# Two groups of record scatters moved from the state update to the stage of normalization and router

## The chip, the cores and the metric

One core of a Trainium2 chip runs the whole program: two graph layers and two feed-forward layers over 3125 nodes. The metric is the device time of one execution in microseconds (us); a kernel's time is the median of its timed runs.

## The reference, cut to what matters

```python
edge_index = jnp.stack([src, dst])
x = x + _L0_gnn_ref(_layernorm(x), edge_index, edge_attr_64, ...)   # messages, sum by node, gated state update
x = x + _L0_ffn_ref(_layernorm(x)[None], ...)[0]                    # router, 2 of 8 experts for each node
x = x + _L1_gnn_ref(_layernorm(x), W, a_src, a_dst, bias, edge_index)  # attention over the edges of each target
x = x + _L1_ffn_ref(_layernorm(x)[None], ...)[0]                    # shared and expert MLPs
```

There are 3125 nodes of 256 numbers and 53125 edges. The first graph layer sums messages by one end of the edge, the second (the attention) by the other end, the target. All weights and data are f32.

## The kernel before, in words

The nodes lie in 25 tiles of 125 (`NT`, `T`), so VectorE and TensorE go over a stage in 25 steps. For the attention the edges must be sorted by the tile of their target. The kernel works out a position for each edge early on (`dst_pos`) and later writes a small record of 8 bytes for each edge to that row of a table in memory, `recs2`: the node's place in its tile and the number of the source. The attention reads this table in order, some 900 us later.

The writing is done by `scatter_records`. It takes the edges in groups: 26 groups (`EC // G` = 416 / 16), each of 16 indirect DMAs issued by GpSimd, each DMA writing 128 records of one per partition. Ahead of a group's DMAs stand three small copies on GpSimd, which build the records and positions in one of two buffers. The copies of a group wait until the buffer's last group has landed; at the end GpSimd waits until all has landed.

The program is a row of stages (`phase`). Within a stage each engine runs its own stream of instructions, and several functions may put work in one stage when they get the same `side`. A stage is over when every engine has come to its end, and the next begins for all at once. So a function placed in a stage costs nothing as long as its engine ends before the slowest. `pipelined` turns a number of steps into a loop of two at a time (`U=2`) with steps ahead of it and behind it written out; when fewer than two turns of the loop would be left, everything is written out.

The stages around the change are, in order:

- the state update: `gru_phase` (TensorE, VectorE, ScalarE), `fill_tokens` (seven DMAs of blanks from SyncE) and groups 0 to 8 of `scatter_records` under the name `sg_`
- `normalize`, `router_phase` (VectorE normalizes, takes statistics again, then TensorE turns and multiplies tile by tile, then VectorE picks two experts) and `load_experts` (16 weight DMAs on SyncE); GpSimd has nothing here
- `dispatch`, which works out a slot for each node
- `send_tokens` (GpSimd scatters) and `shift_biases` (TensorE)
- `expert_phase`, with groups 9 to 25 of `scatter_records` under the name `sd_`
- `combine_phase`, then the second `normalize` with `attention_rows`, and so on to `attention_phase`, which reads `recs2`

Of the kernel before, what the change touches and what calls it, by code (L numbers as in the profile page):

```python
# [20 lines left out]
EC = 416  # L21
PADS = B * EC - E
G = 16
EARLY = 9
REC = EA + 2

EB = (E + (B - 1) * NT) // B
# [13 lines left out]
def pipelined(eng, n, stages, U=2, row=None):  # L41

    most = max(st[0] for st in stages)
    first, end = (most + 2 * U - 1) // U, n // U
    if end - first < 2:
        first = end = (n + most + U - 1) // U
    looking = [(st[0], st[2]) for st in stages if len(st) > 2]  # L50
    back = max((lag for lag, _ in looking), default=0)
    back += -back % 4
    ahead = U - min((lag for lag, _ in looking), default=0)

    def numbers(start, count):
        if not looking or count <= 0:
            return []
        return eng.bass.values_load_multi_w_load_instructions(
            row[0:1, bass.ds(start, count)], engines=[eng.engine], min_val=0, max_val=looking[0][1],
            skip_runtime_bounds_check_because="dispatch has clamped every number of the row to 0..J-1")[1]  # L60

    def peeled(k):
        start = max(U * k - back, 0)
        found = numbers(start, min(U * k + ahead, n) - start)
        for s in range(U * k, min(U * k + U, n + most)):
            for lag, fn, *top in stages:
                if 0 <= s - lag < n:
                    fn((s - lag) // U, (s - lag) % U, *([found[s - lag - start]] if top else []))

    for k in range(first):  # L70
        peeled(k)
    if end > first:
        with eng.Fori(first, end) as k:
            found = numbers(k * U - back, back + ahead)
            for par in range(U):
                for lag, fn, *top in stages:
                    fn(k + (par - lag) // U, (par - lag) % U, *([found[back + par - lag]] if top else []))
        for k in range(end, (n + most + U - 1) // U):
            peeled(k)
# [7 lines left out]
def after(eng, sem, count):  # L87

    if not isinstance(count, int) or count > 0:
        eng.wait_ge(sem, count)  # L90
# [38 lines left out]
@contextmanager  # L129
def phase(nc, shared=None):  # L130

    if shared is not None:
        yield shared
    else:
        with ExitStack() as ctx:
            yield Pool_(nc, ctx, ExitStack())
# [203 lines left out]
def scatter_records(nc, m, name, recs, pos_i, local, other_i, attrs, shared=None, first=0, last=EC // G):  # L340

    W = recs.shape[1]
    groups = last - first
    with phase(nc, shared) as a:
        rec = [a.sb(f"{name}rec{b}", [B, G, W]) for b in range(2)]
        pos = [a.sb(f"{name}pos{b}", [B, G], I32) for b in range(2)]
        attr_in = [a.sem(f"{name}attr_in{b}") for b in range(2)]
        built = a.sem(name + "built")  # L350
        sent = m.indirect_sems(2)
        block = a.block()

        if attrs is not None:
            view = attrs.rearrange("(p c) a -> p c a", p=B)

            @block.sync
            def _(sp):
                def load(k, b):
                    after(sp, sent[b], 16 * G * k)  # L360
                    sp.dma_start(rec[b][:, :, 0:EA], view[:, bass.ds((first + 2 * k + b) * G, G), :]).then_inc(attr_in[b], 16)
                pipelined(sp, groups, [(0, load)])

        @block.gpsimd
        def _(pool):
            def build(k, b):
                c = bass.ds((first + 2 * k + b) * G, G)
                after(pool, sent[b], 16 * G * k)
                pool.sem_inc(m.tick, 1)
                nc.gpsimd.tensor_copy(rec[b][:, :, W - 2], local[:, c])  # L370
                nc.gpsimd.tensor_copy(rec[b][:, :, W - 1].bitcast(I32), other_i[:, c])
                nc.gpsimd.tensor_copy(pos[b][:, :], pos_i[:, c]).then_inc(built, 1)

            def scatter(k, b):
                pool.wait_ge(built, 2 * k + b + 1)
                if attrs is not None:
                    pool.wait_ge(attr_in[b], 16 * (k + 1))
                pool.sem_inc(m.tick, 1)
                for g in range(G):
                    nc.gpsimd.indirect_dma_start(  # L380
                        out=recs, out_offset=bass.IndirectOffsetOnAxis(ap=pos[b][:, g:g + 1].bitcast(U32), axis=0),
                        in_=rec[b][:, g, :], in_offset=None).then_inc(sent[b], 16)
            pipelined(pool, groups, [(1, scatter), (0, build)])
            for b in range(2):
                pool.wait_ge(sent[b], 16 * G * ((groups + 1 - b) // 2))
# [463 lines left out]
def load_experts(nc, m, w1, w2, shared=None):  # L849

    with phase(nc, shared) as a:
        block = a.block()

        @block.sync
        def _(sp):
            for e in range(NEX):
                sp.dma_start(m.w1s[:, 2 * e:2 * e + 2, :], w1[e].rearrange("(k p) h -> p k h", p=B)).then_inc(m.weights_in, 16)
                sp.dma_start(m.w2s[:, 8 * e:8 * e + 8, :], w2[e].rearrange("(j p) d -> p j d", p=B)).then_inc(m.weights_in, 16)
# [108 lines left out]
def fill_tokens(nc, m, tokens, shared=None):  # L967

    per = MB * B // B
    some = 8  # L970
    with phase(nc, shared) as a:
        blank = a.sb("t_blank", [B, some, D])
        cleared, filled = a.sem("t_cleared"), a.sem("t_filled")
        block = a.block()
        view = tokens.rearrange("(p r) c -> p r c", p=B)

        @block.gpsimd
        def _(pool):
            nc.gpsimd.memset(blank[:, :, :], 0.0).then_inc(cleared, 1)

        @block.sync
        def _(sp):
            sp.wait_ge(cleared, 1)
            with sp.Fori(0, per // some) as i:
                sp.dma_start(view[:, bass.ds(i * some, some), :], blank[:, :, :]).then_inc(filled, 16)
            sp.wait_ge(filled, 16 * (per // some))
# [1069 lines left out]
def build(nc, io):  # L2056
    m = Mem()
    Pool_.last = None
    with ExitStack() as ctx:
# [20 lines left out]
        with ExitStack() as first:  # L2080
# [37 lines left out]
            with phase(nc) as side:  # L2118
                gru_phase(nc, m, side)
                fill_tokens(nc, m, io["tokens"], side)  # L2120
                scatter_records(nc, m, "sg_", io["recs2"], m.dst_pos, m.dst_local, m.src_i, None, side, 0, EARLY)
        with ExitStack() as moe:
            c = Pool_(nc, moe)
            m.expert = c.sb("expert", [T, 2 * NT])
            m.weight = c.sb("weight", [T, 2 * NT])
            m.slot = c.sb("slot", [T, 2 * NT], I32)
            m.block_expert = c.sb("block_expert", [1, MB], I32)
            m.b1s = c.sb("b1s", [B, NEX * 8])
            m.w1s = c.sb("w1s", [B, NEX * 2, HID])
            m.w2s = c.sb("w2s", [B, NEX * 8, D])  # L2130
            with ExitStack() as inner:
                d = Pool_(nc, inner)
                m.ln = d.sb("ln", [T, NT, D])
                m.mv = d.sb("mv", [T, NT, 2])
                m.rstd = d.sb("rstd", [T, NT])
                with phase(nc) as side:
                    normed = normalize(nc, m, "l1_", m.ln, side)
                    router_phase(nc, m, io["L0_ffn_Wr"], io["L0_ffn_br"], normed, side)
                    load_experts(nc, m, io["L0_ffn_W1"], io["L0_ffn_W2"], side)
                dispatch(nc, m, "dm_", m.expert[:, :], T, 2 * NT, NEX, 1, MB, m.slot[:, :], None,  # L2140
                         io["expert_dram"], m.block_expert[:, :], B)
                with phase(nc) as side:
                    send_tokens(nc, m, io["tokens"], side)
                    shift_biases(nc, m, io["ln_b_cols"], io["b1_cols"], side)
            with phase(nc) as side:
                expert_phase(nc, m, io["tokens"], io["answers"], io["ln_g_cols"], io["b2_row"], side)
                scatter_records(nc, m, "sd_", io["recs2"], m.dst_pos, m.dst_local, m.src_i, None, side, EARLY)
            combine_phase(nc, m, io["answers"])
        m.ln = a.sb("ln2", [T, NT, D])
        m.mlp = [a.sb(name, shape) for name, shape in (  # L2150
# [78 lines left out]
```

## Time and profile before

| | |
|---|---|
| median of 3 timed runs | 2975.66 us (2973.4 to 2978.98) |
| the profiled execution, its time | 2979.39 us |
| its span, first to last instruction | 2977.5 us |
| mean granted TensorE clock | 0.863 |
| busy share: TensorE, VectorE, ScalarE, GpSimd | 65%, 59%, 33%, 64% |

The busy shares are means over stages with different limits, and none of them is near 100%. Which engine sets the pace has to be read stage by stage. Times in the rows below count from the start of the span.

### The profile page before, as it was taken

The numbers are of one execution on the slowest core, as the hardware profiler recorded it, in microseconds if no ns is written. First come the engines' busy times: TensorE is split into PE (matmuls) and PEld (weight loads), VectorE is DVE, ScalarE is ACT, GpSimd is POOL, SyncE is SP. The second block draws the span as 40 slices with busy tenths as digits, with TensorE's granted clock in tenths as the row PEclk, the third lists the DMA queues.
The fourth block names the chain that finished last, engine by engine and source line by source line (L and its number), as shares of the span: only waits on it lengthen the run. The fifth ranks groups of instructions, "written<-read, shape, count | busy, mean of one in ns | idle before, by whom it ended". The sixth has DMA issues, their size and how long they took to land. (4 is left out here: it accounts for less than half of the span.)

```text
span 2977.5 us, 53318 instructions
## 1 busy us (share of the span) xinstructions
PE 1940.8 (65%) x10366; PEld 1546.1 (52%) x10367; DVE 1753.1 (59%) x5814; ACT 993.0 (33%) x3238; POOL 1896.0 (64%) x2013
## 2 busy tenths in 40 slices
PE   0015000089999999998365999990556676666787
PEld 0002000077878778665365999990345554555455
DVE  8728860067777777567331222224768887888556
ACT  0001000055555555433201333330334454544442
POOL 3767777767766666477157777737367777777320
PEclk9998555599999999999557999995779899988799
DMA  6244222144444444500622111113244444446100
GB/s 243 49 102 94 56 49 56 42 125 129 121 116 118 115 116 115 158 1 1 226 58 63 37 38 38 36 32 77 61 98 106 106 106 105 106 105 126 14 14 30
DMA packets 336233, 252.06 MB, mean 85 GB/s; under 512 B 252811, under 2 KB 291907, under 8 KB 333682
## 3 DMA queue, kind: packets, MB, share of 16 engines
q0 software_dynamic: 82816, 146.48, 19.1%
q1 hardware_dynamic: 245456, 97.32, 12.8%
q10 hardware_dynamic: 7842, 7.06, 0.8%
q14 instruction: 91, 0.75, 0.1%
q8 instruction: 28, 0.46, 0.1%
HBM read 189.45 MB, written 60.54 MB: 84 GB/s over the span
## 5 line engine op out<-in xcount | busy, mean ns | idle before, releaser
L1372 POOL DMA_INDIRECT sb_a_got<-scratch_table,sb_a_rec x464 | 449.7, 969 | 176.3 <-issue 121.3
L558 POOL DMA_INDIRECT sb_m_got<-scratch_b_table,sb_m_rec x440 | 419.1, 952 | 198.0 <-DVE sb_m_msg L581 92.6
L1925 POOL DMA_INDIRECT scratch_recs<-sb_rec,sb_ss_pos x384 | 370.6, 965 | 131.2 <-issue 119.3
L1491 PE MATMUL ps_a_po<-sb_a_got,sb_a_probT 128*125 128x258 f32 x928 | 291.5, 442 | 180.0 <-issue 120.2
L380 POOL DMA_INDIRECT scratch_recs<-sb_sd_rec,sb_sd_pos x272 | 272.0, 1000 | 95.3 <-issue 81.5
L1491 PEld LDWEIGHTS ps_a_po<-sb_a_got,sb_a_probT 128*125 128x125 f32 x928 | 178.0, 213 | 232.0 <-issue 162.0
L642 PE MATMUL ps_m_seg<-sb_m_msg,sb_m_oh 128*125 128x257 f32 x880 | 263.6, 381 | 17.8 <-issue 17.4
L632 PE MATMUL ps_m_pre<-sb_w1c,sb_m_attrT 128*128 128x256 f32 x880 | 262.9, 380 | 0.3 <-ACT sb_m_ohT L606 0.3
L624 PE MATMUL ps_m_pt<-sb_ident,sb_m_attr 128*128 128x128 f32 x220 | 60.6, 276 | 300.5 <-issue 300.5
L581 DVE TENSOR_TENSOR sb_m_msg<-ps_m_pre,sb_m_got 128x256 f32<-128x256 f32 x440 | 186.7, 424 | 104.0 <-PE ps_m_pre L634 101.6
L587 DVE TENSOR_TENSOR sb_acc<-sb_acc,ps_m_seg 125x257 f32 x440 | 186.1, 423 | 68.8 <-issue 39.4
L634 PE MATMUL ps_m_pre<-sb_a,sb_m_ohT 125*128 x1320 | 217.6, 272 | 0.0
L1117 PEld LDWEIGHTS ps_e_ph<-sb_e_tokT,sb_e_wg 128*128 128x128 f32 x1792 | 212.5, 195 | 8.3 <-ACT sb_e_tokT L1139 5.5
L1117 PE MATMUL ps_e_ph<-sb_e_tokT,sb_e_wg 128*128 128x128 f32 x1792 | 213.0, 278 | 4.9 <-ACT sb_e_tokT L1139 3.7
L1456 ACT ACTIVATE sb_a_score<-sb_a_score,sb_a_top 125x256 f32<-125x256 f32 x232 | 117.8, 508 | 278.0 <-DVE sb_peak L1425 220.5
L1146 ACT ACTIVATE sb_e_hid<-ps_e_ph,sb_b1s 128x128 f32<-128x128 f32 x448 | 121.9, 383 | 265.2 <-PE ps_e_ph L1117 265.2
L1168 DVE TENSOR_TENSOR sb_e_ans<-ps_e_py,sb_e_b 128x256 f32<-128x256 f32 x56 | 23.8, 425 | 311.1 <-PE ps_e_py L1127 311.1
L1127 PE MATMUL ps_e_py<-sb_w2s,sb_e_hid 128*128 x896 | 202.5, 379 | 0.0
L611 ACT ACTIVATE sb_m_msg<-sb_m_msg 128x256 f32<-128x256 f32 x440 | 185.5, 422 | 46.6 <-DVE sb_m_msg L581 31.4
L624 PEld LDWEIGHTS ps_m_pt<-sb_ident,sb_m_attr 128*128 128x128 f32 x220 | 31.1, 141 | 303.4 <-issue 300.6
L632 PEld LDWEIGHTS ps_m_pre<-sb_w1c,sb_m_attrT 128*128 128x128 f32 x880 | 167.0, 190 | 25.6 <-ACT sb_m_ohT L606 0.6
L598 ACT COPY sb_m_attr<-sb_m_rec 128x128 f32<-128x128 f32 x220 | 68.5, 311 | 324.7 <-DMA sb_m_rec<-scratch_recs 324.7
(330 smaller groups left out, 4566.4 us busy)
## 6 DMA issues: line engine op xcount, KB each, us to landing
scratch_recs<-sb_fs_blank SPq DMA_DIRECT2D x11, 1320.0 KB, 16.5
sb_m_rec<-scratch_recs SPq DMA_DIRECT2D x220, 66.0 KB
sb_rec<-in_edge_attr SPq DMA_DIRECT2D x26, 512.0 KB
sb_w1s<-in_L_ffn_W SPq DMA_DIRECT2D x8, 1024.0 KB, 12.9
sb_w2s<-in_L_ffn_W SPq DMA_DIRECT2D x8, 1024.0 KB, 11.6
sb_a_got<-scratch_table,sb_a_rec POOLq DMA_INDIRECT x464
scratch_tokens<-sb_t_blank SPq DMA_DIRECT2D x7, 1024.0 KB
sb_e_tok<-scratch_tokens SPq DMA_DIRECT2D x56, 128.0 KB, 2.0
```

Source lines behind the costliest of these rows:

```text
L380: nc.gpsimd.indirect_dma_start(out=recs, out_offset=bass.IndirectOffsetOnAxis(ap=pos[b][:, g:g + 1].bitcast(U32), axis=0), in_=rec[b][:, g ...
L558: nc.gpsimd.indirect_dma_start(out=got[b][:, :], out_offset=None, in_=b_table, in_offset=bass.IndirectOffsetOnAxis(ap=rec[b // 2][:, b % 2 ...
L581: nc.vector.tensor_tensor(msg[b % 4][:, 0:D], p_pre[b % 2][:, 0:D], got[b][:, :], ALU.add).then_inc(added, 1)
L587: nc.vector.tensor_tensor(tile_of(m.acc, t), tile_of(m.acc, t), p_seg[b % 2][:, 0:D + 1], ALU.add).then_inc(taken, 1)
L632: nc.tensor.matmul(p_pre[b % 2][:, 0:D], attrT[b // 2 % 2][:, :], w[:, b % 2, :], start=True, stop=False)
L634: last = nc.tensor.matmul(p_pre[b % 2][:, 0:D], ohT[b % 4][:, :], tile_of(m.a, t)[:, i * D:(i + 1) * D], start=False, stop=(i == 2))
L642: nc.tensor.matmul(p_seg[b % 2][:, 0:D + 1], oh[b][:, :], msg[b % 4][:, :], start=True, stop=True).then_inc(summed, 1)
L1117: last = nc.tensor.matmul(p_h[b][j // 4][:, (j % 4) * B:(j % 4 + 1) * B], wg[b][:, i, j * B:(j + 1) * B], tokT[b][:, i, :], start=(i == 0) ...
L1127: last = nc.tensor.matmul(p_y[b][:, 0:D], hid[b][:, j, :], tile_of(w2s, e * 8 + j), start=(j == 0), stop=(j == 7))
L1372: nc.gpsimd.indirect_dma_start(out=got[b][:, h, :], out_offset=None, in_=table, in_offset=bass.IndirectOffsetOnAxis(ap=rec[b][:, h, 1:2].b ...
L1491: last = nc.tensor.matmul(p_o[b % 2][:, 0:HC], probT[b % 4][:, h * T:(h + 1) * T], got[b][:, h, :], start=(h == 0), stop=(h == 1))
L1925: nc.gpsimd.indirect_dma_start(out=recs, out_offset=bass.IndirectOffsetOnAxis(ap=at.bitcast(U32), axis=0), in_=rec[b][:, g, :], in_offset= ...
```

## The change

One constant becomes two: `EARLY` falls from 9 to 7 and `MIDDLE` is 9. The state update keeps groups 0 to 6. Groups 7 and 8 are scattered by a new call, `se_`, in the stage of normalization and router. The experts' stage keeps groups 9 to 25.

```diff
-EARLY = 9
+EARLY, MIDDLE = 7, 9
...
                     load_experts(nc, m, io["L0_ffn_W1"], io["L0_ffn_W2"], side)
+                    scatter_records(nc, m, "se_", io["recs2"], m.dst_pos, m.dst_local, m.src_i, None, side, EARLY,
+                                    MIDDLE)
...
                 expert_phase(nc, m, io["tokens"], io["answers"], io["ln_g_cols"], io["b2_row"], side)
-                scatter_records(nc, m, "sd_", io["recs2"], m.dst_pos, m.dst_local, m.src_i, None, side, EARLY)
+                scatter_records(nc, m, "sd_", io["recs2"], m.dst_pos, m.dst_local, m.src_i, None, side, MIDDLE)
```

On GpSimd before, this is the end of the update's stream: the loop's last rows, the last two groups, the branch that ends the stage (L135), and then at once the scatters of the sent tokens (L1010 and on).

```order
L73 REGISTER_ALU
L73 COMPARE_AND_BRANCH
L380 DMA scratch_recs<-sb_sg_rec,sb_sg_pos 59808x2 x16
L370 COPY sb_sg_rec<-sb_dst_local 128x16
L371 COPY sb_sg_rec<-sb_src_i 128x16
L372 COPY sb_sg_pos<-sb_dst_pos 128x16
L380 DMA scratch_recs<-sb_sg_rec,sb_sg_pos 59808x2 x16
L135 UNCONDITIONAL_BRANCH
L1010 UNCONDITIONAL_BRANCH
```

On GpSimd in the changed kernel, between the end of the update and the sent tokens, stand the two moved groups (`sb_se_rec` and `sb_se_pos` are their buffers).

```order
L135 UNCONDITIONAL_BRANCH
L364 UNCONDITIONAL_BRANCH
L370 COPY sb_se_rec<-sb_dst_local 128x16
L371 COPY sb_se_rec<-sb_src_i 128x16
L372 COPY sb_se_pos<-sb_dst_pos 128x16
L380 DMA scratch_recs<-sb_se_rec,sb_se_pos 59808x2 x16
L370 COPY sb_se_rec<-sb_dst_local 128x16
L371 COPY sb_se_rec<-sb_src_i 128x16
L372 COPY sb_se_pos<-sb_dst_pos 128x16
L380 DMA scratch_recs<-sb_se_rec,sb_se_pos 59808x2 x16
L135 UNCONDITIONAL_BRANCH
L1010 UNCONDITIONAL_BRANCH
```

GpSimd's stream gained 32 DMAs and 6 copies in a stage where it had none, and the update's stream lost as many; its loop is gone as well, and its seven groups are written out one after the other.

On TensorE, at the start of the dispatch, the semaphores of the stage before are cleared (L125), ahead of the dispatch's first matmul.

```order
 L135 UNCONDITIONAL_BRANCH
 L122 UNCONDITIONAL_BRANCH
-L125 ISA x17
+L125 ISA x20
 L268 UNCONDITIONAL_BRANCH
 L271 MATMUL ps_dm_p_before<-sb_dm_count,sb_upper 125x8
```

Three more are cleared there, those of the new call.

## Rows read from the trace of the kernel before

**Rows 1.** Windows: core, busy time and count by engine, clock, DMA share, GB/s
```profile
core 0: us, PE busy (x) PEld busy (x) DVE busy (x) ACT busy (x) POOL busy (x), PEclk, DMA share, GB/s
1434.93:1493.56 58.63, 29.44 (x150) 28.98 (x150) 30.46 (x153) 20.93 (x55) 0.00 (x0) 0.50 0.78 287
1232.00:1412.60 180.60, 171.02 (x650) 108.39 (x650) 118.25 (x275) 63.12 (x149) 134.56 (x158) 0.97 0.13 42
1412.60:1434.93 22.33, 0.00 (x0) 0.00 (x0) 0.02 (x1) 0.00 (x0) 13.84 (x15) 0.50 0.02 1
```

**Rows 2.** Timeline, end of the update: start us, duration us, engine, line
```profile
1412.19 0.43 DVE L821 BATCH_NORM_STATS2 sb_stats<-sb_x 125x6 f32<-125x256 f32 x1
...
1429.74 0.96 POOL L380 DMA_INDIRECT scratch_recs<-sb_sg_rec,sb_sg_pos  x1 [0.30 <-issue]
1434.93 0.39 SPq L885 DMA_DIRECT2D sb_r_w<-in_L_ffn_Wr  x1
```

**Rows 3.** Timeline of GpSimd in the update: first scatters of groups 1 and 2, last of group 7
```profile
1233.53 1.04 POOL L380 DMA_INDIRECT scratch_recs<-sb_sg_rec,sb_sg_pos  x1 [0.87 <-POOL sb_sg_pos L372]
...
1254.84 0.98 POOL L380 DMA_INDIRECT scratch_recs<-sb_sg_rec,sb_sg_pos  x1 [0.81 <-POOL sb_sg_pos L372]
...
1384.68 0.97 POOL L380 DMA_INDIRECT scratch_recs<-sb_sg_rec,sb_sg_pos  x1 [0.30 <-issue]
```

**Rows 4.** Scatters and DMA rate from 1230 to 1256 us, in 40 slices
```profile
GB/s 0 0 0 0 0 403 403 403 403 403 403 403 403 380 416 328 379 391 379 353 329 378 405 403 392 316 405 379 367 354 303 378 405 379 217 67 13 2 0 0
...
L380 POOL DMA_INDIRECT scratch_recs<-sb_sg_rec,sb_sg_pos x17: 957/962/1037, 1233.5 to 1254.8; - x17
...
DMA to landing us min/median/max: 2.1/2.1/2.1
```

**Rows 5.** Timeline where the second normalize follows the combine
```profile
2097.14 0.43 DVE L1212 BATCH_NORM_STATS2 sb_stats<-sb_x 125x6 f32<-125x256 f32 x1
2097.84 0.40 SPq L1237 DMA_DIRECT2D sb_h_w<-in_wg  x1
```

**Rows 6.** Timeline of VectorE in normalization and router, and its end
```profile
1438.08 8.44 DVE L840 TENSOR_SCALAR sb_ln<-sb_x,sb_l_mv,sb_l_rstd  x25 [0.43 <-DVE sb_l_rstd L404]
1446.86 8.26 DVE L394 BATCH_NORM_STATS2 sb_r_stats<-sb_ln  x25 [0.34 <-DVE sb_ln L840]
...
1493.56 0.07 DVE L225 MEMSET sb_dm_one<- 128x8 f32 x1 [0.56 <-PEq L135]
```

**Rows 7.** Timeline at the start of the experts' stage
```profile
1591.28 0.33 SPq L1080 DMA_DIRECT2D sb_e_gain<-in_ln_g_cols  x1
...
1592.70 1.01 POOL L380 DMA_INDIRECT scratch_recs<-sb_sd_rec,sb_sd_pos  x1 [0.85 <-POOL sb_sd_pos L372]
```

**Rows 8.** DMA from 1435 to 1500 us: rate, and weight loads' landing
```profile
GB/s 6 37 290 382 385 420 413 379 413 418 381 403 418 389 393 425 395 387 424 400 384 418 411 382 409 421 381 361 16 0 0 0 0 0 0 0 5 0 0 0
...
sb_w1s<-in_L_ffn_W SPq DMA_DIRECT2D x8, 1024.0 KB, 12.9
```

**Rows 9.** TensorE's longest waits from 1430 to 1600 us; bias shift's start
```profile
PE ps_dm_p_before L271 <- DVE sb_dm_count L236: 8.7, 1, 8.7
...
1512.57 54.77 PE L1044 MATMUL ps_b_pb<-sb_b_shift,sb_w1s 128*128 128x1 f32 x256 [15.51 <-DMA sb_b1s<-in_b_cols]
```

**Rows 10.** Instructions: duration ns min/median/max, first and last start
```profile
L1006 DVE TENSOR_SCALAR sb_t_xn<-sb_ln,sb_mv,sb_rstd x25: 401/412/460, 1510.5 to 1575.0; 125x256 f32 x20, 125x256 f32<-125x256 f32 x5
...
L840 DVE TENSOR_SCALAR sb_ln<-sb_x,sb_l_mv,sb_l_rstd x50: 403/408/415, 1438.1 to 2109.0; - x50
...
L1160 DVE TENSOR_SCALAR sb_e_wg<-sb_w1s,sb_e_gain x104: 733/746/978, 1597.1 to 1966.8; 128x1024 f32 x104
...
L1160 DVE TENSOR_SCALAR sb_e_wg<-sb_w1s,sb_e_gain x6: 744/746/749, 1980.6 to 1995.7; 128x1024 f32 x6
...
L380 POOL DMA_INDIRECT scratch_recs<-sb_sd_rec,sb_sd_pos x272: 957/962/1484, 1592.7 to 1966.4; - x136
```

**Rows 11.** Windows, one at the end of the update (columns of rows 1)
```profile
1409.00:1410.00 1.00, 0.00 (x0) 0.00 (x0) 0.84 (x2) 0.10 (x1) 0.86 (x4) 0.50 0.01 0
```

## The prediction

> **What bounds the kernel now.** I read the views in this order. The windows first, to see the stretch that the change touches, then the timeline at its two ends, then the rows of the scatters and of the work that will run beside them.
>
> The kernel is a row of stages, and each ends when all engines have come to its end. So a stage costs what its slowest engine takes, and only that. The windows [rows 1] show three stretches. In the state update (1232 to 1412.6 us) TensorE is busy 171 of 180.6 us: it sets the pace there, and GpSimd sends scatters beside it. Then comes a stretch of 22.33 us in which TensorE, VectorE and ScalarE do nothing (VectorE 0.02 us) and only GpSimd works (13.84 us). Then comes the stage of normalization and router (58.63 us), in which GpSimd does nothing at all (x0).
>
> The timeline [rows 2] shows the same with its instructions. VectorE's last one of the update, the statistics of the last tile, starts at 1412.19 and takes 0.43, so it ends at 1412.62. GpSimd's 144th scatter starts at 1429.74 and ends at 1430.70. Its data must land, and only then does the next stage begin: SyncE's first load of it starts at 1434.93. VectorE waited all that time. So in this place the path to the end runs through GpSimd's scatters, not through the update.
>
> **The change part by part.** The 26 groups of 16 scatters are split 9 and 17 before, and 7, 2 and 17 after. The third part is the same nine to twenty-five as before; nothing is added or removed in number. What moves is two groups: 32 scatters and 6 small copies.
>
> *Term 1, the end of the update.* The seventh group's last scatter starts at 1384.68 and is done at 1385.65 [rows 3]. With seven groups GpSimd is through there, and with the 4.23 us that lie between the end of its last scatter and the next stage (1430.70 to 1434.93 [rows 2]) it is out of the way at about 1390. That is 22.7 us before VectorE ends. The loop over the middle groups also becomes straight code, since seven groups are too few for it. The straight groups before are no slower: the first starts at 1233.53, the second at 1254.84, which is 21.31 us [rows 3], while all nine groups together take 1429.74 - 1233.53 = 196.2 us for 143 steps, 1.372 each, or 21.95 for a group. The blank rows of the token buffer, which SyncE also sends in this stage, are gone by about 1254: the rate falls from 379 to 13 GB/s there [rows 4]. So what ends last now is VectorE at 1412.62.
>
> How soon does the next stage start when VectorE ends last? The same normalize code follows VectorE's statistics a second time, after the combine: they start at 2097.14 and end at 2097.57, and SyncE's first load of the next stage starts at 2097.84 [rows 5]. That is 0.27 us. So the stage starts at 1412.62 + 0.27 = 1412.89 in place of 1434.93: **22.04 us less**. The other boundary where no transfer is waited for, router to dispatch, has VectorE idle for 0.56 us [rows 6]; with this one the gain is 21.75.
>
> *Term 2, does GpSimd now hold up normalization and router?* Call the start of that stage t0. It lasts 58.6 us (1434.93 to 1493.56 [rows 6]), all of it a chain of VectorE and the router. GpSimd's clock in it: in the expert stage the first load stands at 1591.28 and the first scatter at 1592.70, so 1.42 us after the start [rows 7]. One group later is 21.3 us [rows 3]. Fifteen more steps of a scatter and its gap, 0.96 + 0.30 = 1.26 us [rows 2], are 18.9, and the last takes 0.96. The last scatter is issued by t0 + 42.6. With the 4.23 us of landing and release it ends at t0 + 46.8. Slack to 58.6: 11.8 us. The cover is VectorE's and the router's chain; if it were gone each scatter would cost its 1.26. No scatter of the second group waits for the first, since each has a buffer of its own. **Cost 0.**
>
> *Term 3, the loads beside them.* This stage also loads 16 MB of expert weights, mostly at 380 to 425 GB/s until about 1480, which is t0 + 46 [rows 8]. A weight transfer takes 12.9 us to land there. The nearest row for a scatter under such a load is the start of the update, where 7 MB of blanks go out at about 400 GB/s: the 17 scatters there keep their 962 ns and land in 2.1 us [rows 4]. I take 2.1. The upper bound is the weights' own 12.9: that puts GpSimd's end at 46.8 + 10.8 = t0 + 57.6, still inside 58.6. In the other direction the scatters could slow the weights. In the 22.33 us in which nothing else moves they take a DMA share of 0.02 [rows 1]; over 43 us that is 0.9 us. The first to wait for the weights is the shift of the biases, in the stage after the dispatch; TensorE starts it at 1512.57 [rows 9], t0 + 77.6, some 32 us after they are in. Cost 0.
>
> *Term 4, VectorE beside GpSimd.* VectorE's first 22 us of the stage lie on the path: 25 normalizing instructions in 8.44 us and 25 statistics in 8.26 [rows 6], now with scatters beside them. The nearest rows: the sent tokens' normalizing instruction, same shape, runs with scatters beside it at 401/412/460 ns against 403/408/415 for this one with none [rows 10]. The experts' weighting runs beside them at 733/746/978 ns, and at 744/746/749 when GpSimd has stopped [rows 10]. So the median moves by 4 ns at most; 50 instructions by 4 ns are 0.2 us. Bounds: 0, and 50 by the largest excess seen (978 - 746 = 232 ns), 11.6 us. I take 0.3, since the medians carry it. In the other direction the 272 scatters beside the experts' weighting have a median of 962 and a longest of 1484 ns [rows 10]; between their first and last start (1592.7 to 1966.4) one takes 373.7/271 = 1.379 us on average, against the 1.372 in the update. GpSimd loses next to nothing.
>
> A rule of the Trainium skill, in SBUF — State Buffer, section "SBUF: two separate sides", says that VectorE and GpSimd share a pair of SBUF ports as an exclusive lock, so that a two-port VectorE instruction and the writing of descriptors shut each other out for a whole instruction. By that rule these two streams should take turns, and the update's gain could be spent here. The medians above speak against a large price; its result is the fourth rival below.
>
> *Term 5, the rest.* TensorE clears 20 semaphores instead of 17 at the start of the dispatch, in a wait of 8.7 us for VectorE [rows 9]. TensorE's granted clock stands at 0.50, its lower level of 1.2 GHz, in the window from 1409 to 1410, in which it has no matmul left [rows 11], and its next work waits for VectorE's 20.2 us (1434.93 to 1455.12 [rows 2, 6]) of the next stage. With the stage 22 us earlier it still starts after the fall, and runs the router at 0.50 as now. Both cost 0. The expert stage has the same 17 groups, whose last starts at 1966.4 while the experts' own work runs on to 1995.7 and beyond [rows 10]; nothing changes there.
>
> **Sum.** -22.04 + 0.3 = -21.7 us. The profiled execution took 2979.39, 3.7 us over the median of the three timed ones; 2979.39 - 21.7 = 2957.7 on its own scale. On the scale of the median 2975.66 - 21.7 = **2954.0 us**. The three timed runs spread over 5.6 us, so less than 0.2% (6 us) can't be told from no change.
>
> **The rivals.**
> 1. *GpSimd ends the router's stage.* If each of the 32 scatters took the longest 1.484 in place of 0.962, they would need 16.7 us more and the stage would end at t0 + 63.5: 4.9 us lost, 2959. With the slow landing of 12.9 on top it is t0 + 74.3: 15.7 lost, 2970. For it: VectorE is busy 16.7 of 17.0 us from 1438.08 on [rows 6], denser than beside the experts. Against: 11.8 us of slack, and no row with both.
> 2. *VectorE is slowed.* 50 instructions by 232 ns: 2954 - 0.3 + 11.6 = 2965. For it: the one at 978. Against: the medians.
> 3. *The change does not shorten the update*, because straight code or another end holds the stage. It would be 2975.7. Against: the seventh group ends 27 us before VectorE does, and nothing else is seen alive in the 22.33 us.
> 4. *Slower.* VectorE's normalizing and statistics each wait out a whole scatter, 0.96 us. The first stands 3.15 us into the stage (1438.08 - 1434.93), when two scatters have gone; 30 remain, 28.8 us. 2954 + 28.8 = 2982.8, 0.24% slower. It needs 0.93 us per scatter to be measurably slower ((21.7 + 6)/30), and 0.72 to eat the gain. That is the mechanism of the skill's rule above. Against: the longest excess seen is 0.23.
>
> **How the numbers follow.** Forecast 0.80; rival 1 0.07; rival 2 0.06; rival 3 0.04; rival 4 0.03. The predicted time is that of the forecast. Its own range is 2954 plus or minus 5 for the spread of runs and the boundary (0.27 to 0.57); that holds about 0.8 with half of rival 1's first price inside. I give 2948 to 2963, which takes in rival 1 without the slow landing and stops short of rival 2's bound. Faster by over 0.2% means under 2969.7: forecast, rival 2 and most of rival 1, 0.92. Within 0.2%: rival 3 and the rest of rival 1, 0.05. Slower 0.03.
>
> **What the changed profile would show.** Term 1: 112 scatters in the update, the last at about 1384; the next stage's first load 0.2 to 0.6 us after VectorE's last statistics; the window with only GpSimd gone. Term 2: 32 scatters in the router's stage, the last issued by about t0 + 42.6, and VectorE's dispatch starting at t0 + 58.6 to 59. Term 3: landing of 2 to 4 us for them, weights in by t0 + 47. Term 4: the 25 normalizing instructions in 8.4 to 8.9 us. Term 5: clock 0.50 in the router. The prediction is wrong if the router's stage lasts over 62 us, if the update's last statistics shift, or if a later stage grows.

## The result and the profile after

| | before | after |
|---|---|---|
| median | 2977.32 us (4 runs, 2973.4 to 2981.83) | 2957.77 us (4 runs, 2956.74 to 2961.7) |
| ratio after / before | | 0.9936, 95% interval 0.9919 to 0.9954 |
| span of the profiled execution | 2977.5 us | 2959.8 us |

The changed kernel is 19.6 us faster by the medians, and the interval reaches from 13.7 to 24.1 us (0.0046 and 0.0081 of 2977.32). I had forecast 21.7 less, 2954.0 us, with a range of 2948 to 2963. A second, larger series gave 0.9924, interval 0.9909 to 0.9938 (below), which is 22.6 us (18.5 to 27.1).

The three windows of the changed kernel that answer to [rows 1] (stretch, length, busy time and count of TensorE, its weight loads, VectorE, ScalarE, GpSimd, then clock, DMA share, GB/s):

```profile
core 0: us, PE busy (x) PEld busy (x) DVE busy (x) ACT busy (x) POOL busy (x), PEclk, DMA share, GB/s
1232.00:1414.39 182.39, 171.22 (x650) 108.60 (x650) 119.11 (x276) 63.81 (x151) 115.84 (x134) 0.97 0.12 41
1414.39:1414.66 0.27, 0.00 (x0) 0.00 (x0) 0.00 (x0) 0.00 (x0) 0.00 (x0) 0.50 0.00 0
1414.66:1473.53 58.87, 29.45 (x150) 28.99 (x150) 30.68 (x153) 20.90 (x55) 31.78 (x38) 0.50 0.79 286
```

The middle stretch has shrunk from 22.33 us to 0.27. GpSimd, which had x0 in normalization and router, has x38 there now (32 scatters and 6 copies), and the stage is 58.87 us long where it was 58.63. TensorE, VectorE and ScalarE are busy for the same time in it as before, within 0.3 us.

The timeline at the end of the update answers to [rows 2] (start us, duration us, engine, line):

```profile
1413.96 0.43 DVE L821 BATCH_NORM_STATS2 sb_stats<-sb_x 125x6 f32<-125x256 f32 x1
1414.66 0.39 SPq L885 DMA_DIRECT2D sb_r_w<-in_L_ffn_Wr  x1
...
1416.06 0.98 POOL L380 DMA_INDIRECT scratch_recs<-sb_se_rec,sb_se_pos  x1 [0.83 <-POOL sb_se_pos L372]
```

VectorE ends at 1414.39 and the next stage starts 0.27 us later, the same 0.27 as in [rows 5]. The first moved scatter stands 1.40 us into the stage, as in [rows 7] (1.42).

And the scatters themselves, in the update and in the stage to which two groups went, each with its time from issue to landing:

```profile
L380 POOL DMA_INDIRECT scratch_recs<-sb_sg_rec,sb_sg_pos x112: 954/958/1207, 1235.1 to 1384.7; - x112
...
DMA to landing us min/median/max: 2.1/2.1/2.4
```

```profile
L380 POOL DMA_INDIRECT scratch_recs<-sb_se_rec,sb_se_pos x32: 954/958/1027, 1416.1 to 1456.4; - x32
...
DMA to landing us min/median/max: 4.9/5.1/6.2
```

In the new place a scatter takes GpSimd the same 958 ns, but it lands in 5.1 us and not in 2.1.

Where the profiled pair differs, stage by stage (lengths in us from the first instruction of each stage to that of the next; "again" and "left out" are two of the experiments below):

| stretch | before | after | again | left out |
|---|---|---|---|---|
| all ahead of the update | 1230.5 | 1232.0 | 1228.4 | 1231.8 |
| state update | 204.4 | 182.7 | 182.4 | 182.0 |
| normalization and router | 58.6 | 58.9 | 58.9 | 58.6 |
| dispatch | 16.8 | 18.3 | 17.6 | 17.3 |
| sent tokens | 81.0 | 81.1 | 81.2 | 81.0 |
| experts | 423.8 | 423.8 | 424.4 | 425.0 |
| combine | 82.7 | 82.5 | 83.1 | 82.5 |
| the rest | 879.7 | 880.6 | 878.8 | 880.0 |

One row carries the whole gain. The 1.5 us ahead of the update, the 1.5 us of the dispatch and the 0.9 us of the rest are why this profiled pair shows 17.7 us and not 21.4. The first and the last of them come and go between executions of the same code; of the dispatch more below.

### The profile page after: what moved, and what is told of

It is laid out like the page before. It is cut to its first block and busy times, and to the rows that moved or that the text cites. A ratio compares the mean times of both kernels' runs of the same rounds, so it can differ in the third digit from the quotient of the medians.

```text
span 2959.8 us, 53300 instructions
## 1 busy us (share of the span) xinstructions
PE 1941.7 (66%) x10366; PEld 1545.9 (52%) x10367; DVE 1752.4 (59%) x5814; ACT 992.3 (34%) x3238; POOL 1891.4 (64%) x2013
## 3 DMA queue, kind: packets, MB, share of 16 engines
q1 hardware_dynamic: 245456, 97.32, 12.9%
## 5 line engine op out<-in xcount | busy, mean ns | idle before, releaser
L642 PE MATMUL ps_m_seg<-sb_m_msg,sb_m_oh 128*125 128x257 f32 x880 | 263.8, 381 | 17.7 <-issue 17.3
```

What stands on the lines that cost most here:

```text
L642: nc.tensor.matmul(p_seg[b % 2][:, 0:D + 1], oh[b][:, :], msg[b % 4][:, :], start=True, stop=True).then_inc(summed, 1)
```

## The experiments

All edits are against the changed kernel. "t0" is the start of normalization and router.

**Again.** The changed kernel, with no edit, five rounds.

> The changed kernel once more, for a tighter interval. My theory (VectorE ends the update, GpSimd hidden in both stages) gives 21.7 us less than before, ratio 0.9927. The single profiled pair shows 20.3 us less at the start of normalization and 17.7 at the end; of the difference 1.5 us arose ahead of the update, 1.5 in the dispatch and 2.2 in the last stage. If these are chance, the ratio is 0.9925 to 0.9935. If they belong to the change, it stays at 0.994.

Measured: 2955.86 us against 2979.33, ratio 0.9924 (0.9909 to 0.9938). The sum of the prediction gives 0.9927. The stretch ahead of the update took 1228.4 us in this execution and the rest 878.8, both less than in the kernel before, so these two differences are chance. The dispatch took 17.6 us, between the 16.8 and 18.3 of the first pair. Every kernel below with the dispatch as it was has 16.9 to 17.8 us there, so the 18.3 is chance, but whether the one trace of the kernel before is short by chance too is open. The forecast of 21.7 lies inside the interval.

**Eight and one.** Is the gain that VectorE takes over as the last engine, or does each scatter taken out count?

```diff
-EARLY, MIDDLE = 7, 9
+EARLY, MIDDLE = 8, 9
```

> Eight groups in the update, one in normalization and router. Before the change the eighth group's last scatter was done at about 1409.4, and 4.2 us later is 1413.6, against 1412.9 where VectorE releases the stage. If the gain is only VectorE taking over as the last engine, this kernel keeps all of it but about 1 us: 20 to 21.5 us less than before. Rival (each scatter taken out of the update counts, 1.3 us a piece or 22 us a group): it would bring half of what two groups bring.

Measured: 2954.51 us, ratio 0.9918 (0.9904 to 0.9932); the intervals of this and of "again" overlap almost wholly. One group brings all that two bring. The rival is dead. The first loss that I had allowed, 1 us, is not there either:

```profile
1402.56 0.96 POOL L380 DMA_INDIRECT scratch_recs<-sb_sg_rec,sb_sg_pos  x1 [0.30 <-issue]
...
1406.34 0.43 DVE L821 BATCH_NORM_STATS2 sb_stats<-sb_x 125x6 f32<-125x256 f32 x1
1407.04 0.39 SPq L885 DMA_DIRECT2D sb_r_w<-in_L_ffn_Wr  x1
```

GpSimd's last scatter ends at 1403.52. With the 4.23 us that I had taken for landing and release, the stage could not have begun before 1407.75, but it begins at 1407.04, and that is VectorE's end plus 0.27. So the 4.23 is not a constant. This comes back below.

**None between.** Do the 32 scatters cost anything beside normalization?

```diff
-EARLY, MIDDLE = 7, 9
+EARLY, MIDDLE = 7, 7
...
-                    scatter_records(nc, m, "se_", io["recs2"], m.dst_pos, m.dst_local, m.src_i, None, side, EARLY,
-                                    MIDDLE)
```

> Seven groups in the update, none in normalization and router, nineteen beside the experts. If those 32 scatters cost nothing where they are, this can't be faster. In the experts' stage the last of 17 groups starts its last scatter at 1948.0 in the changed kernel; two groups more end at about 1948 + 44 + 1 + 4.2 = 1997.2, the combine starts at 1996.7. So 0 to 1.5 us slower than the changed kernel, 20 us less than before. Rival (the scatters do cost something beside normalization): it is 2 us or more faster than the changed kernel.

Measured: 2958.95 us, ratio 0.9928 (0.9915 to 0.9942). Not faster, as expected, and by the medians 3.1 us slower than "again", with overlapping intervals. The profile shows normalization and router at 58.6 us and the experts' stage 428.4 us long, 4.6 longer than in the changed kernel. The end of VectorE's wait for the next stage, in this kernel and then in the changed one:

```profile
1997.91 0.15 DVE L1199 COPY sb_c_pos<-sb_slot 125x1 int32<-125x1 int32 x1 [5.28 <-PEq L135]
```

```profile
1996.73 0.15 DVE L1199 COPY sb_c_pos<-sb_slot 125x1 int32<-125x1 int32 x1 [2.29 <-PEq L135]
```

VectorE waited 5.28 us against 2.29, so GpSimd held the end by 3.0 us, where I had expected at most 1.5. The nineteen groups are too many for that stage. The other 1.6 us arose before VectorE's last work, and their cause is open.

**Three between.** Does GpSimd set the end once the slack is used up?

```diff
-EARLY, MIDDLE = 7, 9
+EARLY, MIDDLE = 7, 10
```

> Seven groups in the update, three in normalization and router, sixteen beside the experts. This goes past the slack of 11.8 us that I worked out: GpSimd's last scatter is then issued at t0 + 42.6 + 21.3 = t0 + 63.9 and the stage ends at t0 + 68.1 in place of 58.9, so 9.3 us slower than the changed kernel and some 11 us less than before. By then the weights are in (t0 + 47), so the last scatter should land in 2.1 us again. Rival (GpSimd is not what would end the stage): no slower than the changed kernel.

Measured: 2968.12 us, ratio 0.9962 (0.9949 to 0.9975): 11.3 us less than before and 12.3 slower than "again" by the medians, where I had expected 9.3. VectorE is through at 1467.85 and idles:

```profile
1409.56 0.39 SPq L885 DMA_DIRECT2D sb_r_w<-in_L_ffn_Wr  x1
...
1472.59 0.96 POOL L380 DMA_INDIRECT scratch_recs<-sb_se_rec,sb_se_pos  x1 [0.30 <-issue]
1479.15 0.07 DVE L225 MEMSET sb_dm_one<- 128x8 f32 x1 [11.29 <-PEq L135]
```

The last issue ends at t0 + 64.0, as worked out (63.9). But the stage ends at t0 + 69.6, not 68.1: 1.4 us more lie behind the last scatter than the 4.23.

**Left out.** The two moved groups scattered nowhere, so that 4096 edges are missing from the attention.

```diff
-                    scatter_records(nc, m, "se_", io["recs2"], m.dst_pos, m.dst_local, m.src_i, None, side, EARLY,
-                                    MIDDLE)
```

> The changed kernel with groups 7 and 8 scattered nowhere: their 4096 edge records are left out, so the attention lacks those edges. It prices the two moved groups where they now stand. My theory: 0, so the same time as the changed kernel within 1 us, and the stage of normalization and router 58.6 to 58.9 us long. Rival (they slow VectorE or the loads beside them): the left-out kernel is 2 us or more faster, with a shorter stage.

Measured: 2954.21 us against 2975.63, ratio 0.9928 (0.9913 to 0.9943), the same as "again". The stage is 58.6 us long without them and 58.9 with them. So they cost 0.2 to 0.3 us where they stand now.

**Late weights.** Why do the moved scatters land in 5.1 us?

```diff
-                    load_experts(nc, m, io["L0_ffn_W1"], io["L0_ffn_W2"], side)
...
-                dispatch(nc, m, "dm_", m.expert[:, :], T, 2 * NT, NEX, 1, MB, m.slot[:, :], None,
-                         io["expert_dram"], m.block_expert[:, :], B)
+                with phase(nc) as side:
+                    dispatch(nc, m, "dm_", m.expert[:, :], T, 2 * NT, NEX, 1, MB, m.slot[:, :], None,
+                             io["expert_dram"], m.block_expert[:, :], B, side)
+                    load_experts(nc, m, io["L0_ffn_W1"], io["L0_ffn_W2"], side)
```

> The changed kernel with the expert weights loaded in the stage of the dispatch instead of in that of normalization and router. In the changed kernel the 32 moved scatters take a median of 5.1 us to land, against 2.1 in the update, where blanks of 8 KB a row moved at the same 400 GB/s. If the weight loads are the cause, the landing falls to 2.1 to 2.4 us here. If it is the place or the data of these scatters, it stays near 5. The whole kernel gets slower, by about 20 us, since the shift of the biases waits for weights that start later.

The same two lines of the moved scatters:

```profile
L380 POOL DMA_INDIRECT scratch_recs<-sb_se_rec,sb_se_pos x32: 954/958/1027, 1414.3 to 1454.6; - x32
...
DMA to landing us min/median/max: 2.1/2.1/2.5
```

With no weight load beside them they land in 2.1 us. The weight loads are the cause. One execution took 2992.43 us, some 36 more than "again", where I had expected about 20. The update, normalization and router were as long as in the changed kernel (58.8 us for the latter); what grew is the dispatch's own stage, 51.0 us against 17.6. SyncE sends off the weight loads in it until 1522.34, and VectorE waits for the stage to end:

```profile
1522.78 0.15 DVE L1004 COPY sb_t_pos<-sb_slot 125x1 int32<-125x1 int32 x1 [42.51 <-PEq L135]
```

So the expected cause, the shift of the biases, was wrong: the stage behind it is 81.1 us long, as in the changed kernel.

**Wide copies, with and without scatters.** The rival by which VectorE and GpSimd shut each other out. In both kernels VectorE makes 32 extra copies ahead of the normalization; in the second the two moved groups are left out.

```diff
             link = chained(dve, chain)
+            if copies:
+                link(nc.vector.memset(wide[0][:, :], 0.0))
+                for i in range(copies):
+                    link(nc.vector.tensor_copy(wide[1][:, :], wide[0][:, :]))
             ln_stats(nc, dve, link, var_ok, rooted, 0, None, mv, stats, stat, rstd)
```

> The changed kernel with 32 extra VectorE copies of 128x1024 f32, about 0.75 us each, ahead of the normalization; the scatters of the same stage run beside them. It tests the rival by which VectorE and GpSimd shut each other out. If they do, the scatters in those 24 us take visibly longer than 0.96 us (a mean of 1.3 or more), or the copies take longer than in the kernel of the same call without scatters beside them. If they don't, both keep their length, and the stage is 24 us longer.

> As the one with 32 extra VectorE copies, but with groups 7 and 8 left out, so nothing runs on GpSimd beside the copies. It gives the length of a copy by itself, about 0.75 us; a copy beside scatters is compared with it. By my theory the two agree within 5%; by the rival the ones beside scatters are longer by 0.2 us or more on average.

The copies beside scatters, then the copies alone (min/median/max in ns):

```profile
L841 DVE COPY sb_l_wide<-sb_l_wide x32: 693/694/695, 1410.2 to 1432.8; 128x1024 f32<-128x1024 f32 x32
```

```profile
L841 DVE COPY sb_l_wide<-sb_l_wide x32: 693/694/695, 1414.1 to 1436.7; 128x1024 f32<-128x1024 f32 x32
```

Scatters of the first kernel, two beside the copies and one after the last copy:

```profile
1426.59 1.15 POOL L380 DMA_INDIRECT scratch_recs<-sb_se_rec,sb_se_pos  x1 [0.30 <-issue]
1428.05 1.15 POOL L380 DMA_INDIRECT scratch_recs<-sb_se_rec,sb_se_pos  x1 [0.30 <-issue]
...
1436.13 0.96 POOL L380 DMA_INDIRECT scratch_recs<-sb_se_rec,sb_se_pos  x1 [0.30 <-issue]
```

VectorE lost nothing: 694 ns each way. GpSimd lost something: a scatter takes 1.15 us beside the copies and 0.96 without, and one follows the other after 1.46 us, not 1.26. A copy follows the other after (1432.8 - 1410.2)/31 = 0.729 us, and two copies are 1.46. So while wide copies run, one scatter goes out in the time of exactly two. The rival asked for a mean of 1.3 us a scatter, or 0.2 us more on a copy; neither is there. Of the 16 scatters beside copies the first took 1.39 us and the others 1.15 or 1.16, a mean of 1.17. What the copies show of the rival is these 0.2 us a scatter, on GpSimd alone; the stage is 83.3 us long with the scatters and 83.1 without. One execution took 2980.14 us, the one without scatters 2982.19.

**Two splits to test a theory of the tail.** Two of the runs above had missed by 1.4 and 1.5 us, both at a stage that GpSimd ends, and one had ended early. GpSimd's queue shows what lies between its last landed scatter and the end of its stage: an instruction called DRAIN, at the line that ends the stage (L135). In the kernel before, at the end of the update (DRAIN with its count and min/median/max in ns, first and last start in us; the longer one is meant), then with three groups between, then at the end of the experts' stage with nineteen groups:

```profile
L135 POOLq DRAIN  x2: 46/1355/2664, 1432.0 to 1434.9; - x2
```

```profile
L135 POOLq DRAIN  x2: 46/2004/3962, 1474.9 to 1479.0; - x2
```

```profile
L135 POOLq DRAIN  x1: 6588/6588/6588, 1991.0 to 1991.0; - x1
```

So the 4.23 us of [rows 2] are 1.3 us from the end of the last issue (1430.70) to the drain at 1432.0, 2.66 of drain, and 0.27 to the next stage. With three groups the drain is 3.96, and with nineteen 6.59. Two more splits were run to see whether the length follows from the number of groups.

```diff
-EARLY, MIDDLE = 7, 9
+EARLY, MIDDLE = 8, 12
```

> Eight groups in the update, four in normalization and router, fourteen beside the experts. The traces so far show that GpSimd, after its last scatter has landed, runs a drain whose length goes with the number of groups in the stage: 1.36 us for 1 or 8 groups, 2.66 for 2 or 9, 3.96 for 3 or 17, 2.66 for 16, 6.59 for 19, 9.20 for 7. That is 1.31 us a group plus 0.04, counted anew after every seven. This theory gives 1.35 us for the eight, 5.27 for the four and 9.20 for the fourteen. Rival (it goes with what follows the stage, or with the total of scatters in the program): lengths off that line, above all not 9.20 for fourteen. By the first, the stage of normalization and router lasts 85.2 to the end of the last issue, + 1.3 to the drain, + 5.27 + 0.25 = 92.0 us.

```diff
-EARLY, MIDDLE = 7, 9
+EARLY, MIDDLE = 10, 16
```

> Ten groups in the update, six in normalization and router, ten beside the experts. The theory of a drain of 1.31 us a group plus 0.04, counted anew after seven, gives 3.96 us for the two stages of ten groups and 7.90 for the one of six. If the drain goes with what stands beside the scatters, the two stages of ten differ. The stage of normalization and router ends at 127.8 + 1.3 + 7.90 + 0.25 = 137.3 us after its start.

GpSimd's drain after four groups and after fourteen, in the first, and after six in the second:

```profile
L135 POOLq DRAIN  x2: 46/2657/5268, 1494.9 to 1500.4; - x2
```

```profile
L135 POOLq DRAIN  x1: 9188/9188/9188, 1907.1 to 1907.1; - x1
```

```profile
L135 POOLq DRAIN  x2: 46/3964/7882, 1583.0 to 1591.0; - x2
```

| groups in the stage | 1 | 2 | 3 | 4 | 6 | 7 | 8 | 9 | 10 | 14 | 16 | 17 | 19 |
|---|---|---|---|---|---|---|---|---|---|---|---|---|---|
| drain, us | 1.35 | 2.66 | 3.96 | 5.27 | 7.88 | 9.20 | 1.36 | 2.66 | 3.97, 3.96 | 9.19 | 2.66 | 3.96 | 6.59 |

All six lengths came out within 0.02 us of what was written down: 1.36, 5.27, 9.19, 3.97, 7.88 and 3.96. Four, six, ten and fourteen groups were new counts; eight had been seen. And normalization and router lasted 1500.5 - 1408.5 = 92.0 us with four groups (92.0 expected) and 1591.2 - 1454.1 = 137.1 with six (137.3). The two stages of ten groups, one beside the update and one beside the experts, agree. So the drain goes with the stage's own number of scatters, 82 ns for each plus 0.04 us, counted anew after every 112. Why 112 the runs don't show, and all counts tried are multiples of 16. Nor does the rule hold for other indirect DMAs: the sent tokens are 50 scatters of wider rows, for which it gives 4.1 us, and their drain in the kernel before is 1.53.

```profile
L135 POOLq DRAIN  x1: 1530/1530/1530, 1589.5 to 1589.5; - x1
```

One execution of each took 2981.86 and 3075.47 us.

## Why the prediction was right, and which of its steps missed

*Term 1, the end of the update: the size was right, one price in it wrong.* The stage shortened from 204.45 to 182.65 us, 21.80 where I had 22.04 (21.75 by the other boundary). VectorE's own end moved by 0.24 us against the start of the update (182.14 to 182.38), which is the rest. The straight code did no harm. But GpSimd was not through at about 1390: the drain after seven groups is the longest of all, 9.20 us.

```profile
L135 POOLq DRAIN  x1: 9197/9197/9197, 1386.9 to 1386.9; - x1
```

It ended at 1396.1. The slack to VectorE's 1414.39 is 18.3 us, where I had 22.7. The step that failed is "with the 4.23 us that lie between the end of its last scatter and the next stage": I took one measured tail for a constant. It depends on the number of scatters. That this miss and the next two cost nothing is the work of the slack, which was larger than all of them; with a smaller slack the same step would have put the time off.

*Term 2, GpSimd in normalization and router: cost 0, confirmed, with less slack than worked out.* The last scatter's issue ended at 1456.38 + 0.96 = t0 + 42.7 (forecast 42.6). Then 4.4 us to the drain and 2.66 of drain, so GpSimd was done at t0 + 49.7 and not 46.8. The slack is 9 us and not 11.8. The kernel with three groups shows what happens past it, and there the constant tail gave 68.1 us where 69.6 were measured.

*Term 3, the loads: the landing missed.* "I take 2.1" and "landing of 2 to 4 us" were wrong: it was 4.9/5.1/6.2. The row that I took it from had blanks going out at the same 400 GB/s, but in rows of 8 KB for each partition out of SBUF; the weights come in, in rows of 4 and 1 KB. The late weights show that the load is the cause; which of these differences matters is not shown. The upper bound of 12.9 held, and the last scatter's landing is not on the path. The weights came in as forecast: the rate falls to 0 at about t0 + 47 (GB/s in 40 slices from 1414 to 1474).

```profile
GB/s 0 37 29 385 380 379 407 424 372 393 420 391 380 412 421 371 388 425 391 383 411 405 380 386 418 403 378 404 421 378 383 72 0 0 0 0 0 0 0 0
```

*Term 4, VectorE beside GpSimd: 0.3 forecast, 0.2 to 0.3 measured.* The two blocks of 25 that answer to [rows 6] kept their 8.44 and 8.26 us:

```profile
1418.05 8.44 DVE L840 TENSOR_SCALAR sb_ln<-sb_x,sb_l_mv,sb_l_rstd  x25 [0.43 <-DVE sb_l_rstd L404]
1426.83 8.27 DVE L394 BATCH_NORM_STATS2 sb_r_stats<-sb_ln  x25 [0.34 <-DVE sb_ln L840]
```

The little that the stage grew stands elsewhere. VectorE's first small instruction after the statistics, L402, took 0.41 us where it had taken 0.18; that is 0.23 us of it. Before and after:

```profile
1436.87 0.18 DVE L402 TENSOR_SCALAR sb_l_rstd<-sb_l_mv 125x25 f32<-125x25 f32 x1
```

```profile
1416.60 0.41 DVE L402 TENSOR_SCALAR sb_l_rstd<-sb_l_mv 125x25 f32<-125x25 f32 x1
```

In the four kernels with no scatters in this stage (before, none between, left out, copies alone) it takes 0.18, in all eight with them 0.41 to 0.43, so this part belongs to the scatters. It is one VectorE instruction that a scatter beside it did lengthen (1416.06 to 1417.04 in the changed kernel). So the size of the term was right by luck: I had spread 0.3 us over 50 instructions, 4 ns each, and it sits in one that I had not counted. Why this one and not the others is open.

*Term 5: no cost, as forecast.* The clock stands at 0.50 in the whole of normalization and router, and the experts' stage is 423.8 us long in both.

*The rivals.* GpSimd as the last engine of the router's stage is real, but it begins with the third group, not with the second. VectorE slowed by 232 ns an instruction, and VectorE waiting out whole scatters, did not come: the 50 instructions kept their time within 0.01 us, and 32 copies, which follow each other half as fast as the normalizing instructions (0.73 us against 0.34), lost 0 ns each. L402's 0.23 us, once in the stage, is all that VectorE lost. (Rival 4's price of 0.93 us a scatter is 0.92: 27.7/30.) The Trainium skill, SBUF — State Buffer, section "SBUF: two separate sides", says that the two engines hold a shared pair of ports as an exclusive lock for a whole instruction. The traces agree on GpSimd's side in one respect, that the scatters fell into step with the copies (one in 1.46 us, two copies in 1.46); they show no waiting of VectorE for a whole scatter of 0.96 us, with L402's 0.23 us the most seen in this stage, and the scatters beside copies are longer by only 0.2 us on average. That the change does nothing fell with the first window.

No version beat the changed kernel beyond the intervals. Eight and one is the nearest (0.9918 against 0.9924), with half as much moved; at its update GpSimd's drain ends at 1406.3, only 0.5 us ahead of VectorE, so it has the thinner margin.

## What to carry to other kernels

In a program of stages, work on an engine that idles in the next stage can be moved there at almost no cost (0.24 us here), up to the slack, and the gain stops as soon as another engine ends the stage: one group moved here brought as much as two, and a third one lost half. Find the engine that ends last from the timeline at the boundary, and find the new last one before putting a number on the gain. Count the tail behind the last instruction with its parts, the landing and the drain, for each new number of transfers, and not from one example.

## What the runs showed of the hardware that I had not expected

- GpSimd's drain at the end of a stage of these scatters is not fixed: 82 ns for each scatter since the last multiple of 112, from 1.35 us after 16 or 128 to 9.20 us after 112 or 224. Thirteen counts fit, all multiples of 16; 50 scatters of the sent tokens, with 1.53 us, don't. Nine groups cost 2.66 us of it at the end of the update before the change; nineteen cost 6.59 at the end of the experts.
- The same scatter of 128 records lands in 2.1 us beside blanks going out at 400 GB/s, and in 5.1 us beside weights coming in at 400 GB/s.
- Beside back-to-back VectorE copies of 0.73 us, scatters left at 1.46 us in place of 1.26, exactly two copies apart, and the copies kept their median of 694 ns. One small VectorE instruction (L402, 125x25) took 0.41 to 0.43 us in all eight kernels with a scatter beside it and 0.18 in the four without.
